# Pairs of convolution tiles projected by Strassen's product in a fused Mamba-2 and FFN kernel

**Profile.** One profiled execution on the slowest core, in us unless ns is written; L12 is line 12 of the kernel. 1 busy time (PEld: TensorE's weight loads), 2 busy tenths in 40 slices (PEclk: granted clock), 3 DMA queues, 4 the chain that ended last, 5 costly groups with the idle time before them and its releaser, 6 DMA issues.

```text
span 756.9 us, 12695 instructions; the slowest of 8 cores (751.3 to 756.9 us)
## 1 busy us (share of the span) xinstructions
PE 720.1 (95%) x3697; PEld 609.3 (80%) x3697; DVE 496.3 (66%) x614; ACT 506.8 (67%) x773; POOL 538.5 (71%) x397
## 2 busy tenths in 40 slices
PE   2989889999999999999999999999999999999876
PEld 2868778788888888888888888888888888888755
DVE  5588857665666667565666667566666657666675
ACT  4576568768756787558755777568756777577843
POOL 2566667668873897658874897568874897478972
PEclk9999999999999999999999999999999999999998
DMA  8334521312330244122230244022231244023342
GB/s 211 91 86 140 195 85 54 142 57 87 110 139 29 84 140 141 55 85 84 84 139 29 85 139 165 32 83 84 84 140 32 84 141 163 29 85 102 95 150 73
DMA packets 21091, 76.30 MB, mean 101 GB/s; under 512 B 2720, under 2 KB 3104, under 8 KB 20000
## 3 DMA queue, kind: packets, MB, share of 16 engines
q1 hardware_dynamic: 19728, 67.03, 27.3%
q10 hardware_dynamic: 1296, 8.45, 3.2%
HBM read 75.15 MB, written 0.33 MB: 100 GB/s over the span
## 4 chain that ended last, share of the span: by engine, by line
PE 83%; DVE 4%; issue 4%; ACT 4%; DMA 2%; POOL 1%; ACTq 0%; SPq 0%; DVEq 0%; POOLq 0%
PE proj L1059 48%; PE bank L1039 11%; PE bank L1120 9%; PE flip L1190 6%; PE bank L1128 3%; PE flip L1192 2%; DVE u L921 2%; DMA raw<-weights 2%; PE bank L1059 1%; ACT w_hi L511 1%; PE bank L1133 1%; DMA u<-x 1%; POOL w_lo L429 1%; PE proj L1161 1%; PE proj L1023 0%
## 5 line engine op out<-in xcount | busy, mean ns | idle before, releaser
L429 POOL TENSOR_TENSOR w_lo<-raw,w_hi 128x512 fp32r<-128x512 f32 x231 | 300.6, 1331 | 73.6 <-ACT w_hi L511 73.5
L921 DVE SCALAR_TENSOR_TENSOR u<-proj,cv,u 128x1021 f32<-128x1021 f32 (+2 forms) x216 | 276.5, 1280 | 80.0 <-ACT u L551 63.6
L473 POOL TENSOR_TENSOR xw_lo<-xw,xw_hi 128x896 fp32r<-128x896 f32 x62 | 131.9, 2129 | 87.8 <-ACT xw_hi L611 87.1
L1059 PE MATMUL proj<-xn_hi,w_lo 128*128 128x512 f32 x584 | 160.0, 396 | 6.0 <-DVE u L921 5.9
L511 ACT ACTIVATE w_hi<-raw 128x512 fp32r<-128x512 f32 x244 | 137.0, 622 | 38.2 <-DMA raw<-weights 38.0
L1059 PE MATMUL proj<-xn_hi,w_hi 128*128 128x512 f32 x584 | 156.6, 390 | 0.0
L1059 PE MATMUL proj<-xn_lo,w_hi 128*128 128x512 f32 x584 | 156.6, 390 | 0.0
L1059 PEld LDWEIGHTS proj<-xn_hi,w_lo 128*128 128x128 f32 x584 | 106.8, 188 | 27.8 <-issue 7.5
L1059 PEld LDWEIGHTS proj<-xn_lo,w_hi 128*128 128x128 f32 x584 | 109.6, 188 | 23.4
L1059 PEld LDWEIGHTS proj<-xn_hi,w_hi 128*128 128x128 f32 x584 | 109.6, 188 | 23.2
L714 ACT ACTIVATE u<-u 128x1024 f32<-128x1024 f32 x68 | 72.0, 1059 | 82.3 <-DVE u L921 82.0
(11 more groups left out here) (167 smaller groups left out, 861.8 us busy)
## 6 DMA issues: line engine op xcount, KB each, us to landing
raw<-weights SPq DMA_DIRECT2D x122, 512.0 KB, 3.4
cum_rows<-cum_rows_all ACTq DMA_DIRECT2D x8, 1024.0 KB, 7.0
u<-x SPq DMA_DIRECT2D x4, 256.0 KB, 4.5
th<-x SPq DMA_DIRECT2D x2, 256.0 KB, 6.9
x_dt<-x SPq DMA_DIRECT2D x2, 256.0 KB, 7.4
seg<-x SPq DMA_DIRECT2D x1, 256.0 KB, 3.5
out<-acc SPq DMA_DIRECT2D x1, 256.0 KB, 2.0
rows<-head_rows SPq DMA_DIRECT2D x1, 192.0 KB, 10.7
```

Of the source, the lines that this page charges most:

```text
L429: pool.tensor_tensor(w_lo[:, j % RING, :], raw[:, j % (2 * RAW_PAIRS), :], w_hi[:, j % RING, :].bitcast(F32), ALU.subtract).then_inc(lo_po ...
L473: pool.tensor_tensor(xw_lo[:, :, c:c + P], xw[:, t % 2, :].rearrange("p (z c) -> p z c", c=P), xw_hi[:, :, c:c + P].bitcast(F32), ALU.subt ...
L921: dve.scalar_tensor_tensor(out=u[n % 2][:, back:S], in0=proj[n % 2][:, 0:S - back], scalar=cv[:, 5 * n + j:5 * n + j + 1], in1=u[n % 2][:, ...
L1059: last = mm(d, a[:, k, :], v[:, k, cols], start=(j == 0 and k == 0), stop=(j == 2 and k == KT - 1))
```

**Timings so far.**

- median of three runs: 758.76 us (758.36 to 830.11)
- the profiled execution's own time: 758.39 us
- its span: 756.9 us
- TensorE busy: 720.1 us (95%), 3697 matmuls
- GpSimd busy: 538.5 us (71%)
- ScalarE busy: 506.8 us (67%)
- VectorE busy: 496.3 us (66%)
- span by chain: TensorE: 83%
- span by chain: VectorE, issue, ScalarE: 4% each
- the projection matmuls (L1059), of the chain: 48%
- granted clock of the eight cores: 0.992 to 0.995

**Computes.**

```python
xn = _layernorm(x)
proj = einsum('bsd,ed->bse', xn, in_proj_w)
gate, hBC, dt = split(proj)                  # 8192, 8192 + 2*8*128, 128
hBC = silu(causal_conv_of_4_taps(hBC, conv_w) + conv_b)
hs, Bm, Cm = split(hBC)
dt = clip(softplus(dt + dt_bias), 0, 100); A = -exp(A_log)
Y = selective_scan(hs * dt, A * dt, Bm, Cm) + hs * D    # in chunks of 128 rows
g = Y * silu(gate)
s = (group_rms_norm(g) * norm_w) @ out_proj_w.T
ffn = (silu(xn @ W_gate.T) * (xn @ W_up.T)) @ W_down.T
out = x + s * silu(ffn)
```

**Patch.** From tile 12 on, tiles n and n+1 are projected together. Their four blocks of weights (two tiles, two halves of the inner dimension) and the four blocks of the window (two halves of rows, two halves of the inner dimension) form a 2 by 2 block product, done in the form of Strassen's product by Winograd: seven block products of six matmuls each in place of eight. Tile n is X, tile n+1 is Y. The sums of the window's blocks are formed once, in slots 8 to 12; the sums of the weights once per pair, by VectorE, and split by ScalarE and GpSimd. Even slots hold six of the products and odd slots the seventh. ScalarE copies Y's upper half into X's upper half (the seed) and a product into SBUF (`m5`), and VectorE adds two sums. To make room in SBUF, `cum_rows` has one buffer, `gy` and `squares` share `y_off` and `y_diag`, `xw` lies mostly in the place of `xw_lo`, `c_t` is `c_u`, and `ff_h` is stored to memory and loaded again at the end.

```diff
+FIRST_PAIR = 12
+LOAD_SUMS = 8
+def opens_pair(n):
+    return FIRST_PAIR <= n < TILES and n % 2 == 0
+def closes_pair(n):
+    return FIRST_PAIR <= n < TILES and n % 2 == 1
+def where(n):
+    if n < FIRST_PAIR:
+        return n % 2
+    return (n // 2 + 1) % 2 if n % 2 == 0 else n // 2 % 2
...
# TensorE
+            def pair_product(dst, w, v, start):
+                for j, (a, b) in enumerate(((w[1], v[0]), (w[0], v[1]), (w[0], v[0]))):
+                    for k in range(2):
+                        last = mm(dst, a[:, k * P:(k + 1) * P], b[:, k, :], start=(start and j == 0 and k == 0),
+                                  stop=(j == 2 and k == 1), skip_group_check=not start)
+                return last
+            def pair_part(n, part_of_pair):
+                p = pair(n)
+                xs = {k: (a, xn_blocks(xn_lo)[k]) for k, a in xn_blocks(xn_hi).items()}
+                x0, x1 = halves(proj[where(n)], 1), halves(proj[where(n)], 0)
+                y0, y1 = halves(proj[where(n + 1)], 1), halves(proj[where(n + 1)], 0)
+                if part_of_pair == 0:
+                    a_hi, a_lo = weight_ready(("in", n))
+                    pe.wait_ge(taps, 3 * (n - 1))
+                    pair_product(y0, (a_hi[:, 0:256], a_lo[:, 0:256]), xs["k01 late"], True).then_inc(pair_mm, 1)
+                    pe.wait_ge(s_lo_set, 2 * p + 1)
+                    pair_product(y1, (s_hi12[:, 0:256], s_lo12[:, 0:256]), x_sum(0), True).then_inc(pair_mm, 1)
+                if part_of_pair == 1:
+                    a_hi, a_lo = weight_ready(("in", n))
+                    pe.wait_ge(x_seed, p + 1)
+                    pair_product(y0, (s_hi12[:, 256:512], s_lo12[:, 256:512]), x_sum(1), False).then_inc(pair_mm, 1)
+                    pair_product(x0, (a_hi[:, 256:512], a_lo[:, 256:512]), xs["k23 late"], False)
+                if part_of_pair == 2:
+                    pe.wait_ge(s_lo_set, 2 * p + 2)
+                    pe.wait_ge(x_part, p + 1)
+                    pair_product(x1, (s_hi4, s_lo4), xs["k23 early"], False).then_inc(proj_mm, 1)
+                    a_hi, a_lo = weight_ready(("in", n + 1))
+                    pair_product(y0, (a_hi[:, 0:256], a_lo[:, 0:256]), x_sum(2), False).then_inc(pair_mm, 1)
+                if part_of_pair == 3:
+                    a_hi, a_lo = weight_ready(("in", n + 1))
+                    pe.wait_ge(y_part, p + 1)
+                    pair_product(y0, (a_hi[:, 256:512], a_lo[:, 256:512]), x_sum(3), False).then_inc(proj_mm, 1)
...
             for s in range(SLOTS):
-                if s < TILES:
+                if opens_pair(s):
+                    pair_part(s, 0)
+                elif closes_pair(s):
+                    pair_part(s - 1, 3)
+                elif s < TILES:
...                                             # the turn of tile s - 2
+                if opens_pair(s):
+                    pair_part(s, 1)
+                    pair_part(s, 2)
...                                             # the bank jobs
# ScalarE, behind the first tap, the high parts and the clamps of its slot
+            def seed(n):
+                act.wait_ge(pair_mm, 4 * pair(n) + 1)
+                act.wait_ge(taps, 3 * n)
+                act.activation(halves(proj[where(n)], 1), halves(proj[where(n + 1)], 1), ACT.Copy).then_inc(x_seed, 1)
+                act.wait_ge(pair_mm, 4 * pair(n) + 2)
+                passed(act, y_part, pair(n))
+                act.activation(m5, halves(proj[where(n + 1)], 0), ACT.Copy).then_inc(m5_set, 1)
# VectorE
+            def weight_sums(n):
...                                             # s1, a21, s2 and s4, each 128x256
+            def first_half_sum(n):
+                x_buf, y_now = proj[where(n)], proj[where(n + 1)]
+                dve.wait_ge(m5_set, pair(n) + 1)
+                dve.wait_ge(pair_mm, 4 * pair(n) + 3)
+                dve.wait_ge(taps, 3 * n)
+                dve.tensor_tensor(halves(x_buf, 0), halves(y_now, 1), m5, ALU.add).then_inc(x_part, 1)
+            def second_half_sum(n):
+                y_now = proj[where(n + 1)]
+                dve.wait_ge(pair_mm, 4 * pair(n) + 4)
+                dve.tensor_tensor(halves(y_now, 0), halves(y_now, 1), m5, ALU.add).then_inc(y_part, 1)
...                                             # its slot, behind the weighing
+                if closes_pair(s):
+                    second_half_sum(s - 1)
                 for b in range(s in (1, 2), 2):
                     read_job(b, s)
+                if opens_pair(s + 1) and s + 1 > FIRST_PAIR:
+                    weight_sums(s + 1)
                 if 2 <= s <= TILES:
                     later_taps(s)
...
+                if opens_pair(s):
+                    first_half_sum(s)
+                x_sums(s)
```

More of the change, by code:

```diff
@@ L144, in slot_weights @@
     w = []
-    if s < TILES:
+    if s < TILES and not closes_pair(s):
         w.append(("in", s))
+    if opens_pair(s):
+        w.append(("in", s + 1))
     if s == 0:
@@ L180, in low_by_dve, with late_split @@
     return (j >= TAIL + 9 or w[0] in ("ffg", "ffu") and w[1] == 2 or w[:2] == ("gate", 1)) and j % 2 == 1
+def late_split(s, w):
+    return opens_pair(s) and POS[w] - RING >= POS[("in", s)]
 LOW_DVE = [sum(low_by_dve(i) for i in range(j + 1)) for j in range(len(STREAM))]
@@ L223, in build_program, with over @@
         u = [sb("u0", [P, S]), sb("u1", [P, S])]
-        th = sb("th", [P, S])
-        xw = sb("xw", [P, 2, OWN])
+        t_place = (nc.sbuf_base + 31) // 32 * 32
+        t_hi, t_lo = sb("t_hi", [P, 4, 2, 512], F32R), sb("t_lo", [P, 4, 2, 512], F32R)
+        def over(name, first, shape, dt=F32):
+            return nc.alloc_sbuf_tensor_at(name, shape, dt, offset=first)
+        ff_h, th, adt_flat, later, ones, cum_h, c_th = (
+            over(name, t_place + 4 * first, [P, n])[:, :] for name, first, n in (
+                ("ff_h", 0, FT * P), ("th", FT * P, S), ("adt", FT * P + S, S), ("later", 3456, P), ("ones", 3584, P),
+                ("cum_h", 3712, P), ("c_th", 3840, P)))
+        t_raw = over("t_raw", t_place + 4 * 4096, [P, 4, 2, 512])
+        y_end = over("y_end", t_place + 4 * 4096, [P, HC])[:, :]
+        s_hi12, s_hi4 = xn_hi[:, 0, 0:512], xn_hi[:, 1, 0:256]
+        s_lo12, s_lo4 = xn_lo[:, 0, 0:512], xn_hi[:, 1, 256:512]
+        s12 = over("s12", xn_place + 4 * KT * S, [P, 512])[:, :]
+        s4 = over("s4", xn_place + 4 * (S + 256), [P, 256])[:, :]
+        m5 = over("m5", xn_place + 4 * (KT * S + S), [P, 512])[:, :]
+        xw = sb("xw", [P, OWN])
+        xw_place = (nc.sbuf_base + 31) // 32 * 32 + 4 * PRE * HC
         xw_hi, xw_lo = sb("xw_hi", [P, PRE, HC], F32R), sb("xw_lo", [P, PRE, HC], F32R)
+        xw_now = over("xw_now", xw_place, [P, PRE, HC])
         x_dt, skip = sb("x_dt", [P, 2, HC]), sb("skip", [P, 2, HC])
         cb_hi, cb_lo = sb("cb_hi", [P, 2, PRE, P], F32R), sb("cb_lo", [P, 2, PRE, P], F32R)
-        c_u, c_th = sb("c_u", [P, P]), sb("c_th", [P, P])
-        c_t = sb("c_t", [P, P])
+        c_u = sb("c_u", [P, P])
+        c_t = c_u
         cb = sb("cb", [P, P])
@@ L238, in build_program @@
         gate = [sb("gate0", [P, HC]), sb("gate1", [P, HC])]
-        y_off, y_diag, gy = sb("y_off", [P, HC]), sb("y_diag", [P, HC]), sb("gy", [P, HC])
-        squares = sb("squares", [P, HC])
+        y_off, y_diag = sb("y_off", [P, HC]), sb("y_diag", [P, HC])
         turned = sb("turned", [P, HT, P])
@@ L243, in build_program @@
         part, acc = sb("part", [P, HID]), sb("acc", [P, HID])
-        ff_h = sb("ff_h", [P, FT * P])
-        cum_rows = [sb("cum_rows0", [P, QUADS * QH, P]), sb("cum_rows1", [P, QUADS * QH, P])]
+        cum_rows = sb("cum_rows", [P, QUADS * QH, P])
         fac = sb("fac", [P, ST, H])
         e_cum = sb("e_cum", [P, H])
-        cum_h, cum_col = sb("cum_h", [P, P]), sb("cum_col", [P, H])
-        ident, causal, later, ones = (sb(n, [P, P]) for n in ("ident", "causal", "later", "ones"))
+        cum_col = sb("cum_col", [P, H])
+        ident, causal = sb("ident", [P, P]), sb("causal", [P, P])
         cv, cv_c = sb("cv", [P, TILES * 5]), sb("cv_c", [P, G * 5])
@@ L261, in whole @@
             return t[:, :, :].rearrange("p a b -> p (a b)")
-        x_rows = [t[:, k * 512:(k + 1) * 512] for t in (u[0], u[1], th, whole(x_dt)) for k in range(2)]
+        x_rows = [t[:, k * 512:(k + 1) * 512] for t in (u[0][:, :], u[1][:, :], th, whole(x_dt)) for k in range(2)]
         z_dt, dt, inv = (whole(t) for t in (mix[0], mix[1], skip))
-        e_z, u_z = ff_h[:, 0:S], whole(xw)[:, 0:S]
+        e_z, u_z = ff_h[:, 0:S], adt_flat
         suffix = z_dt
-        adt = whole(xw)[:, 0:S].rearrange("p (z h) -> p z h", h=H)
+        adt = adt_flat.rearrange("p (z h) -> p z h", h=H)
         ff_th, ff_g = y_off, y_diag
@@ L344, in tile_used, with y_buf, xw_raw, xn_blocks @@
                 job_done(eng, w[0], w[1] // 2, w[1] % 2)
+        def y_buf(hg):
+            return y_end if hg == 2 * G - 1 else y_off
+        def xw_raw(t):
```

(102 more changed lines are left out.)

67 lines of the change are left out of this document (45 added, 22 removed).

**Predicted.** The prediction took a loop through all engines as the bound: 21.6 us a pair on average, 97 us lost in all, or about 40 with no wait for jobs; nearer the first, it forecast 835 us, range 775 to 872.

**After the run.** Change in run time: +40.5%.

The changed kernel takes 1067.95 us (median of 10 runs), the kernel before 759.19 in the same comparison: a ratio of 1.405 (95% interval 1.403 to 1.407), 309 us slower. The forecast of 835 us named the right side and the wrong size.

The account below looks back on a forecast made before the run.

Parts of the forecast that it names:

- the path: From the third block product's wait for the seed: a loop through all engines, 19.5 to 20 us per pair against TensorE's about 17.
- the sum of one turn of the loop: Seed to seed: products, half sum, job readings, weight sums, taps, weighing, seed copy and hand-overs, 19.5 to 20 us per pair.
- the nine positions of the pairs: Turns vary with the bank job read before the taps; over these positions 21.6 us on average, 97 us lost in all.
- a past product: A 4.76 us TensorE bank job that VectorE reads before the taps; behind it the loop grows to 24 us or more.
- The four block products: TensorE's work from the seed until VectorE can form the pair's second half sum, 5.5 us.
- the 41 saved: TensorE, seven block products a pair, 9.5 us in place of 10.9: 41 us less over 30 pairs.
- The weight sums: VectorE, ahead of the taps: estimated as four half-size operations, 1.4 us per pair.
- the weighing: VectorE, between the two tiles' taps: weighing a tile, 1.09 us and two small ones of 0.28.
- The mild case: The pair loop with no wait for jobs: a loss of about 40 us in all.
- The other side: VectorE and ScalarE run ahead, seed in place in time: most of 41 us arrive, about 728 us; faster by over 2%, 0.10.

**Why the prediction was wrong in size.**

**Right: the path.** The forecast was that the third block product, which waits for the seed and so for the taps of the tile just before, closes a loop through TensorE, VectorE and ScalarE that is longer than TensorE's own 17 us for a pair. This loop is the main cause of the slowdown. With all else of the change kept but no tile paired the kernel took 785.28 us, ratio 1.031, so that the pairs make 284 of the 309 us. With that wait put into this kernel alone, in every second slot and without a single operation more, it took 867.69 us, 86 us longer, and TensorE's waits at that place came to 66 us. With the pairs it took 1067.95 us, a seed every 28.6 us where TensorE's own work is 17. TensorE waited 96.5 us for the seed itself, in 27 of 30 pairs. That the rest of the loss comes from work put into the loop is borne out by three removals, one at a time: cutting two of VectorE's three taps to 8 columns took 75 us off though VectorE was only 59% busy, leaving out the weight sums and their splits 61, and moving TensorE's bank jobs of the even slots ahead of the wait for the seed, with the same work, 62. A kernel with the work of the pairs but without the wait for the seed was not run, so what that work would cost outside such a loop is open.

**Failed: the sum of one turn of the loop, "going through the nine positions of the pairs gives 21.6 us on average, a loss of 3.2 each".** The turns were to take 19 to 20 us, and 24 or more behind a past product. They took 20.2 to 35.1 us, 28.6 on average, and the loss is (1067.95 - 759.19) / 30 = 10.3. Where nothing else interfered the sum was good: the seeds at 549.32 and 569.48 us are 20.2 us apart, but only three turns of 29 were so. These terms were too small or absent:

- *The four block products, counted as 5.5 us.* Behind a wait of 4.5 us they took 7.95, with the granted clock at 0.50 for the first 3.8 us; behind one of 0.4 us, at a clock of 1.00, they took 5.74. No term stood for the clock. From their start to VectorE's second half sum it took 7.3 us on average over the 30 pairs and 5.8 in the seven fastest: 1.5 us a pair, an estimate of 45 us for the clock. TensorE's busy time grew by more, 115 us (720.1 less the 41 saved makes 679, and 794.1 were needed), so the greater part of that fell beside this stage. Filling the wait with 12 repeated matmuls a pair raised the clock from 0.86 to 0.91, shortened the stage by 0.76 us and gave 20 us back.
- *The weight sums, estimated at 1.4 us.* The four operations averaged 0.60, 0.90, 0.54 and 0.62 us (2.7 in all), and in the turn that began at 521.78 us the stage took 3.75, from 534.54 to 538.29. Alone one takes 0.41. The excess comes when GpSimd works at the same time (the trace of it stands at the end).
- *Jobs that VectorE doesn't read were counted as free.* ScalarE reads the gates and half of the output products, and does it ahead of the first tap, on which VectorE's taps wait. The first tap itself, 1.2 us, was in no term. ScalarE also has one tile's silu ahead of the next tile's first tap: from the end of one tile's taps, at 542.3 us, to the start of the other's at 545.17 there were 2.9 us, where the prediction had 1.65 for the weighing and 0.7 for a job. Putting TensorE's jobs of the even slots ahead of the third product gave back 62 us, 2.1 a pair; this moved the jobs that VectorE reads as well, and the clock rose with it, so the size of this term alone is open.
- *The low parts of the weights.* TensorE waited 49.5 us for them, 12.8 of them ahead of the first pair; in none of the terms. GpSimd forms them behind other work, the splits of the weight sums with it. In the seven waits that are left the taps two tiles back, for which the product waits too, were done 2.3 us before it started, so about 16 us are the low parts' own. When the taps were cut, this wait rose to 80.4 us, so it is a loop of nearly the same length, and shortening one gives only half back.
- *The loads of the next weights.* They were in no term. The load waits until GpSimd's low part has freed the buffer, and ScalarE waits for the load ahead of a first tap. Eleven of the 29 turns have one in the chain of waits, 3.3 to 5.2 us each, 42 us in all, and took 32.3 us on average, the other eighteen 26.3. With the wait alone, without the work of the pairs, the loads had 0% of the chain of waits, in the changed kernel 5%. No run took them out by themselves.

**Missed: the start.** The prediction had no term for the sums of the window's blocks, which are formed once. Without pairs two products wait 6.8 and 9.0 us there for the low parts of weights, and TensorE gets through 373 matmuls in 90 us where it had 456. At the rate of the kernel before, 90 us for 471, the 83 are 16 us, an estimate, of the 18 to 26 us by which the kernel without pairs was slower. In the changed kernel these two waits are 6.8 and 12.8 us. No run left only these sums out.

**The mild case, "with no wait for jobs the loss is about 40 us", was not tested.** The wait alone, with none of the pairs' added work but with the jobs still read ahead of the taps, already cost 86 us.

**The other side, that the seed would be in place in time, did not happen.** VectorE and ScalarE can't run ahead, because each tile's taps need the product that the previous seed let through. The 180 matmuls, 41 us at the rate before, were saved in count, and nothing of it showed in the time.

How the parts share the 200 us beyond the wait alone is open: the three removals were tried one at a time, and each shifts waits to the next loop.

**What to carry to other kernels.**

When TensorE is the bottleneck and the other engines are two thirds busy, a smaller matmul count can be worth nothing once a product depends on what the others did in the slot just before, in place of a whole slot earlier. Before counting saved matmuls, walk the dependence from one such wait to the next, with each engine's program order in it and every instruction that stands ahead of the one waited for, on all engines. If that loop comes near TensorE's own time, add to it for the clock, for contention, for loads that start when a buffer comes free, and for the second-longest loop: here they made 3.2 us of loss into 10.3.

**What the hardware showed that was not expected.**

**More matmuls, less time.** Two products of the changed kernel's timeline, one behind each of two seeds:

```profile
522.66 1.19 PE L1276 MATMUL proj<-t_hi,xn_lo 128*128 128x512 f32 x2 [4.53 <-ACT proj L718]
...
523.65 1.05 PE L1276 MATMUL proj<-t_lo,xn_hi 128*128 128x512 f32 x2
...
528.15 0.62 PE L1276 MATMUL proj<-xn_lo,xn_hi 128*128 128x512 f32 x2
...
550.69 0.63 PE L1276 MATMUL proj<-t_lo,xn_hi 128*128 128x512 f32 x2
```

Two matmuls of the same shape take 1.05 us behind the wait of 4.5 us, where the granted clock is 0.50 (from 522.7 to 526.5 us), the lower level of 1.2 GHz. They take 0.62 at 528 us and behind the second seed, where it is 1.00, the level of 2.4 GHz. The mean clock of the core was 0.855, against 0.995 before. With 360 matmuls repeated in such waits the clock was 0.91 and the kernel, at 1045.59 us, 20 us faster. The Trainium skill, page "TensorE: Matmul & The Clock Gate", section "What's actually happening", says that the throttled state of 1.2 GHz is the default and activity releases it; the runs here agree.

**A small VectorE sum held for a GpSimd operation.** The timeline of the changed kernel:

```profile
504.97 0.41 DVE L1105 TENSOR_TENSOR s<-raw 128x256 f32<-128x256 f32 x1
...
505.31 2.11 POOL L547 TENSOR_TENSOR xw_lo<-xw,xw_hi 128x896 fp32r<-128x896 f32 x1 [6.12 <-ACT xw_hi L703]
...
505.49 2.22 DVE L1107 TENSOR_TENSOR raw<-raw 128x256 f32<-128x256 f32 x1
...
507.62 0.41 DVE L1108 TENSOR_TENSOR s<-s,raw 128x256 f32<-128x256 f32 x1
```

The sum that starts at 505.49 ends at 507.7, just behind GpSimd's operation at 507.4, and takes 2.22 us where its neighbours take 0.41. So it is with all: of the 120 sums of this size 98 took at most 0.49 us, and the 22 others, 1.31 to 2.22, each started behind the start of a GpSimd operation and ended 0.3 us behind its end. The taps, which read one operand from PSUM, kept their mean of 1.28 us in both kernels. The Trainium skill, page "SBUF — State Buffer", section "SBUF: two separate sides", says that VectorE with two SBUF inputs and GpSimd contend for a shared port pair as an exclusive lock, so that the later one blocks; the trace agrees with this. The sums are such operations, and they stand in the loop.
